# The last group's output weights in a buffer of their own, their splitting shared out anew, and the sum over partitions between the last products

**Trace summary.** The page is one execution under the profiler, slowest core; times in us unless marked ns, Lnnn a source line. Parts: engine busy times, 40 slices in busy tenths (PEclk is TensorE's granted clock), DMA queues, the critical chain, the costliest instruction groups (busy, mean ns, idle before and its releaser), DMA issues.

```text
span 388.2 us, 7844 instructions
## 1 busy us (share of the span) xinstructions
PE 376.6 (97%) x2673; PEld 273.5 (70%) x2673; DVE 290.8 (75%) x586; ACT 280.0 (72%) x491; POOL 140.8 (36%) x108
## 2 busy tenths in 40 slices
PE   7999999999999999998999999999999999999996
PEld 2758523223222238997999799999989999876785
DVE  0659788888895225896894988878695887988995
ACT  1241577888878623768986999699796989999822
POOL 0600100000000000055775777669584776661000
PEclk9999999999999999999999999999999999999999
DMA  7913597885430000699898796969969695370000
GB/s 232 413 38 64 104 366 240 276 313 137 135 115 3 0 2 2 223 405 409 306 388 331 247 378 230 405 260 343 385 241 373 233 370 217 100 333 0 0 2 27
DMA packets 12020, 83.90 MB, mean 216 GB/s; under 512 B 2672, under 2 KB 3824, under 8 KB 6112
## 3 DMA queue, kind: packets, MB, share of 16 engines
q1 hardware_dynamic: 11904, 83.54, 59.2%
q10 hardware_dynamic: 96, 0.10, 0.1%
HBM read 79.37 MB, written 0.33 MB: 205 GB/s over the span
## 4 chain that ended last, share of the span: by engine, by line
PE 78%; DVE 7%; DMA 6%; ACT 4%; issue 3%; POOL 1%; SPq 0%; POOLq 0%; ACTq 0%; DVEq 0%
PE ps L1248 25%; PE ps L1276 9%; PE ps L1074 8%; PE ps L1063 7%; PE ps L1040 7%; PE ps L1371 6%; DMA wo<-in_wout 5%; PE ps L1004 4%; PE ps L996 3%; PE ps L1329 3%; DVE arena_b L809 2%; ACT wo_high L574 2%; DMA arena_a<-in_ctx 1%; DVE yw_low L855 1%; PE ps L1313 1%
## 5 line engine op out<-in xcount | busy, mean ns | idle before, releaser
L721 DVE TENSOR_REDUCE small<-ps 128x1 f32<-128x1024 f32 x64 | 75.5, 1220 | 12.8 <-PE ps L1040 11.9
L438 POOL TENSOR_TENSOR wo_low<-wo,wo_high 128x1024 fp32r<-128x1024 f32 x30 | 71.1, 2392 | 30.8 <-DVE yw_low L855 15.5
L525 ACT ACTIVATE arena_a<-ps 128x512 f32<-128x512 f32 x128 | 67.3, 601 | 16.6 <-PE ps L1063 16.3
L1248 PE MATMUL ps<-xT,wg 128*128 128x128 f32 x576 | 67.1, 275 | 0.0
L1248 PEld LDWEIGHTS ps<-xT,wg 128*128 128x128 f32 x576 | 65.7, 192 | 0.0
L1248 PE MATMUL ps<-xT,wx 128*128 128x128 f32 x512 | 59.2, 276 | 0.0
L1248 PEld LDWEIGHTS ps<-xT,wx 128*128 128x128 f32 x512 | 57.8, 192 | 1.2 <-issue 1.2
L809 DVE SCALAR_TENSOR_TENSOR arena_b<-ps,cpar,arena_b 128x127 f32<-128x127 f32 (+2 forms) x168 | 44.3, 339 | 3.0 <-ACT arena_b L550 3.0
L574 ACT ACTIVATE wo_high<-wo 128x1024 fp32r<-128x1024 f32 x32 | 31.9, 1045 | 14.9 <-DMA wo<-in_wout 14.9
L432 POOL TENSOR_TENSOR arena_b<-arena_b,cscol 128x512 f32<-128x512 f32 x32 | 32.3, 1043 | 23.0 <-DMA arena_b<-cs_rows 23.0
L1063 PE MATMUL ps<-arena_b 98*128 98x512 bf16 x128 | 40.0, 382 | 0.5 <-ACT arena_a L525 0.5
(11 more groups left out here) (160 smaller groups left out, 621.7 us busy)
## 6 DMA issues: line engine op xcount, KB each, us to landing
wx<-in_wx SPq DMA_DIRECT2D x8, 2048.0 KB, 7.8
wg<-in_wg SPq DMA_DIRECT2D x8, 2048.0 KB, 8.9
wo<-in_wout SPq DMA_DIRECT2D x8, 2048.0 KB, 8.0
we<-in_we SPq DMA_DIRECT2D x8, 1024.0 KB, 10.2
arena_b<-cs_rows SPq DMA_DIRECT2D x8, 1024.0 KB, 8.3
arena_a<-in_ctx SPq DMA_DIRECT2D x2, 1024.0 KB, 12.6
wg<-in_wbc SPq DMA_DIRECT2D x1, 2048.0 KB, 11.3
wo<-in_wbc SPq DMA_DIRECT2D x1, 2048.0 KB, 8.9
```

The source lines that it names most:

```text
L438: pool.tensor_tensor(wo_l[:, 2 * q:2 * q + 2], wo_v[:, 2 * q:2 * q + 2], wo_h[:, 2 * q:2 * q + 2], ALU.subtract).then_inc(wol_ready, 1)
L525: act.activation(pb[:, b % 8], ps[:, score_bank(s, b), :], ACT.Exp, scale=SCALE).then_inc(probs, 1)
L721: dve.tensor_reduce(mx[:, c:c + 1], ps[:, 2 * (c % 2):2 * (c % 2) + 2, :], AX.XY, ALU.max).then_inc(row_maxed, 1)
L1248: last = pe.matmul(ps[:, banks + b // HB, P * (b % HB):P * (b % HB) + P], w[:, b, k], xT[:, k], start=k == 0, stop=k == KC - 1)
```

**Timings so far.**

| | before |
|---|---|
| median of 3 runs | 389.21 us (388.52 to 389.95) |
| the profiled execution: its own time | 390.23 us |
| its span in the trace | 388.2 us |
| TensorE busy | 376.6 us (97%) |
| VectorE busy | 290.8 us (75%) |
| ScalarE busy | 280.0 us (72%) |
| GpSimd busy | 140.8 us (36%) |
| load of one group's output weights, issue to landing (median) | 8.0 us |
| granted TensorE clock | 1.0 over the whole span |

**Computes.**

```python
def _L0_attn_ref(hidden_states, in_proj_w, conv_w, conv_b, dt_bias, D, norm_w, out_proj_w):
    ...
    y = _ssd(x.reshape(Bsz, S, NH, HD), Bm.reshape(Bsz, S, NG, SS), Cm.reshape(Bsz, S, NG, SS), D, dt, dt_bias)
    y = y.reshape(Bsz, S, INTER)
    yg = y * jax.nn.silu(gate)
    yg_g = yg.reshape(Bsz, S, NG, GROUP)          # NG = 8 groups of GROUP = 1024
    rstd = jax.lax.rsqrt(jnp.mean(jnp.square(yg_g), axis=-1, keepdims=True) + EPS)
    out = (yg_g * rstd).reshape(Bsz, S, INTER) * norm_w
    return out @ out_proj_w.T

def _L0_ffn_ref(x, W_gate, b_gate, W_e, b_e):
    logits = x @ W_gate + b_gate
    _, top_idx = jax.lax.top_k(logits, TOP_K)     # 2 of 8 experts
    y_all = jax.nn.relu(jnp.einsum('bsd,edh->bseh', x, W_e) + b_e)
    y = jnp.take_along_axis(y_all, top_idx[..., None], axis=2)
    return y.mean(axis=2)
x = x + _L0_xattn_ref(_layernorm(x), ctx_4096, ctx_4096, ...)
x = x + _L0_attn_ref(_layernorm(x), ...)
x = x + _L0_ffn_ref(_layernorm(x), ...)
```

**Patch.** The last group's output weights are loaded into the memory of experts 1 and 2 (`we[:, 1:3]`), right behind the load of the last gate weights and without a wait for the output product of the group before. Experts 1 and 2 are loaded into `wo` instead, when that product is done. GpSimd copies two of the four quarters of the last group's weights to `wo_h` and makes all four low quarters; ScalarE makes the other two high quarters, one behind each silu of the gate, and VectorE makes no low quarter any more. VectorE waits for each half of the gate by itself in the last group, and makes the second half of expert 0's low part ahead of the addition of the group before, and the second half of expert 1's behind the low part of x. TensorE's sum over partitions of the last group moves from behind the output products to the middle of the third of them. The filler products stay as they were.

```diff
@@ -160,8 +160,17 @@
 
 
         weo_h = wo_h[:, :, :].rearrange("p (s k) n -> p s k n", s=2)
-        wel_h = wo_l[:, :, :].rearrange("p (s k) n -> p s k n", s=2)
-        e_high = [(wex_h, weg_h, weo_h, wel_h)[p // 2][:, p % 2] for p in range(NE)]
+        e_high = [(wex_h, weg_h, weo_h, we_l[:, 1:3])[p // 2][:, p % 2] for p in range(NE)]
+        wo_v7 = we[:, 1:3].rearrange("p e k n -> p (e k) n")
+        wo_l7 = we_l[:, 1:3].rearrange("p e k n -> p (e k) n")
+        moved = wo[:, :].rearrange("p (s k n) -> p s k n", s=2, k=KC)
+        moved_l = wo_l[:, :, :].rearrange("p (s k) n -> p s k n", s=2)
+
+        def raw(e):
+            return moved[:, e - 1] if e in (1, 2) else we[:, e]
+
+        def low(e):
+            return moved_l[:, e - 1] if e in (1, 2) else we_l[:, e]
         wc_v = wo[:, :].rearrange("p (b k f) -> p b k f", b=GB, k=KC)
         wo_v = wo[:, :].rearrange("p (b n) -> p b n", b=GB)
 
@@ -320,7 +329,7 @@
             sp.dma_start(wgate[:], d["wgate"]).then_inc(ld_wdt, 16)
             sp.dma_start(wg[:], d["wbc"][0]).then_inc(ld_wg, 16)
             def load_expert(e, done):
-                sp.dma_start(we[:, e], d["we"][e]).then_inc(done, 16)
+                sp.dma_start(raw(e), d["we"][e]).then_inc(done, 16)
 
             sp.wait_ge(v_psum, 4)
             for i in range(SLOTS, KVH):
@@ -346,29 +355,28 @@
             sp.wait_ge(proj_psum, 4)
             sp.dma_start(wo_v, d["wout"][0]).then_inc(ld_wo, 16)
 
...
-            reload(NG - 1, last=True)
+            sp.dma_start(wo_v7, d["wout"][NG - 1]).then_inc(ld_wo7, 16)
+            sp.wait_ge(o_psum, NG - 1)
             for e in range(1, SLOTS):
                 load_expert(e, ld_we12)
             for h in range(2):
@@ -438,6 +446,18 @@
                 pool.tensor_tensor(wo_l[:, 2 * q:2 * q + 2], wo_v[:, 2 * q:2 * q + 2],
                                    wo_h[:, 2 * q:2 * q + 2], ALU.subtract).then_inc(wol_ready, 1)
 
+            def last_weights_high(q):
+                pool.tensor_copy(wo_h[:, 2 * q:2 * q + 2], wo_v7[:, 2 * q:2 * q + 2]).then_inc(woh_pool, 1)
+
+            def last_weights_low(q):
+
+                if q < 2:
+                    pool.wait_ge(woh_pool, q + 1)
+                else:
+                    pool.wait_ge(woh_ready, (NG - 1) * 4 + q - 1)
+                pool.tensor_tensor(wo_l7[:, 2 * q:2 * q + 2], wo_v7[:, 2 * q:2 * q + 2],
+                                   wo_h[:, 2 * q:2 * q + 2], ALU.subtract).then_inc(wol_ready, 1)
+
             def group_rstd(g):
                 pool.wait_ge(gvar_ready, g + 1)
                 pool.tensor_tensor(grstd, gvar, neghalf, ALU.pow).then_inc(grstd_ready, 1)
@@ -448,15 +468,22 @@
                     pool.wait_ge(ywl_ready, g * 2)
                     weights_low(g - 1, 2)
                     weights_low(g - 1, 3)
-                if not last:
+                if last:
+                    pool.wait_ge(ld_wo7, 16)
+                    pool.wait_ge(o_psum, NG - 1)
+                    last_weights_high(0)
+                else:
                     decay_differences(g + 1)
                 skip_term(g, first)
                 if not first:
                     pool.wait_ge(conv_step, g * 24 + 72)
                 conv_params(g + 3)
+                if last:
+                    last_weights_high(1)
                 if not first:
                     group_rstd(g - 1)
-                weights_low(g, 0)
+                if not last:
+                    weights_low(g, 0)
 
             pool.wait_ge(cs_step, 2)
             decay_differences(0, first=True)
@@ -465,7 +492,8 @@
             with pool.Fori(2, NG - 1) as g:
                 group(g)
             group(NG - 1, last=True)
-            weights_low(NG - 1, 1)
+            for q in range(4):
+                last_weights_low(q)
             group_rstd(NG - 1)
             rstd_of(2)
 
@@ -568,6 +596,11 @@
                 act.wait_ge(yg_ready, g * 2 + 2)
                 act.activation(sq, yg.rearrange("p b n -> p n b"), ACT.Square).then_inc(sq_done, 1)
 
+            def last_weights_high(q):
+                act.wait_ge(ld_wo7, 16)
+                act.wait_ge(o_psum, NG - 1)
+                act.activation(wo_h[:, 2 * q:2 * q + 2], wo_v7[:, 2 * q:2 * q + 2], ACT.Copy).then_inc(woh_ready, 1)
+
             def weights_high(g, qs):
                 act.wait_ge(ld_wo, g * 16 + 32)
                 for q in qs:
@@ -602,7 +635,7 @@
 
                 e = ORDER[p]
                 for h in range(2):
-                    act.activation(e_high[p][:, 2 * h:2 * h + 2], we[:, e, 2 * h:2 * h + 2],
+                    act.activation(e_high[p][:, 2 * h:2 * h + 2], raw(e)[:, 2 * h:2 * h + 2],
                                    ACT.Copy).then_inc(weh_ready, 1)
 
             def group(g, first=False, last=False):
@@ -627,9 +660,12 @@
                 for h in range(2):
                     act.wait_ge(gate_psum, g * 2 + h + 1)
                     act.activation(ps[:, 2 + h, :], ps[:, 2 + h, :], ACT.Silu).then_inc(sg_done, 1)
-                    if h == 0:
+                    if last:
+                        last_weights_high(2 + h)
+                    elif h == 0:
                         weights_high(g, (0,))
-                weights_high(g, (1, 2, 3))
+                if not last:
+                    weights_high(g, (1, 2, 3))
 
             group(0, first=True)
             with act.Fori(1, NG - 1) as g:
@@ -826,13 +862,13 @@
                                       ps[:, 6 + h, :].rearrange("p (g n) -> p g n", g=4),
                                       tri.unsqueeze(1).to_broadcast([P, 4, P]), ALU.mult).then_inc(cb_ready, 1)
 
-            def gated(g, first=False):
+            def gated(g, first=False, last=False):
 
                 dve.wait_ge(xd_ready, g + 1)
                 if not first:
                     dve.wait_ge(sq_done, g)
-                dve.wait_ge(sg_done, g * 2 + 2)
                 for h in range(2):
+                    dve.wait_ge(sg_done, g * 2 + (h + 1 if last else 2))
                     at = slice(HB * h, HB * h + HB)
                     dve.wait_ge(y_psum, g * 2 + h + 1)
                     dve.tensor_tensor(yg[:, at], ps[:, 4 + h, :].rearrange("p (b n) -> p b n", b=HB),
@@ -856,18 +892,12 @@
                                                         ALU.mult, ALU.subtract)
                     last.then_inc(ywl_ready, 1)
 
-            def weights_low(g, q):
-
-                dve.wait_ge(woh_ready, g * 4 + q + 1)
-                at = slice(2 * q, 2 * q + 2)
-                dve.tensor_tensor(wo_l[:, at], wo_v[:, at], wo_h[:, at], ALU.subtract).then_inc(wol_last, 1)
-
             def expert_low(p, hs=(0, 1)):
 
                 e = ORDER[p]
                 for h in hs:
                     dve.wait_ge(weh_ready, p * 2 + h + 1)
-                    dve.tensor_tensor(we_l[:, e, 2 * h:2 * h + 2], we[:, e, 2 * h:2 * h + 2],
+                    dve.tensor_tensor(low(e)[:, 2 * h:2 * h + 2], raw(e)[:, 2 * h:2 * h + 2],
                                       e_high[p][:, 2 * h:2 * h + 2], ALU.subtract).then_inc(wel_ready, 1)
 
             def group_variance(g):
@@ -903,7 +933,7 @@
                     sum_squares(g - 1, first=second)
                 times_dt(g, (0,))
                 if last:
-                    expert_low(0)
+                    expert_low(0, (0,))
                 for c in range(4):
                     dve.wait_ge(decay_done, g * 4 + c + 1)
                     dve.tensor_tensor(em[:, c], em[:, c], cbm[:, bass.ds(g, 1)].to_broadcast([P, 4, P]),
@@ -911,6 +941,8 @@
                 times_dt(g, (1,))
                 if not first:
                     group_variance(g - 1)
+                    if last:
+                        expert_low(0, (1,))
                     add_group(g - 1)
 
             group(0, first=True)
@@ -918,19 +950,18 @@
             with dve.Fori(2, NG - 1) as g:
                 group(g)
             group(NG - 1, last=True)
-            gated(NG - 1)
+            gated(NG - 1, last=True)
             operand_low(NG - 1)
-            for q in (2, 3):
-                weights_low(NG - 1, q)
             sum_squares(NG - 1)
             group_variance(NG - 1)
             add_group(NG - 1)
             dve.wait_ge(o_added, NG)
             layer_norm(2)
-            expert_low(1)
+            expert_low(1, (0,))
             dve.wait_ge(x_parts, 1)
             dve.tensor_tensor(x_l, ps[:, 6, :].rearrange("p (k n) -> p k n", k=KC), x_h,
                               ALU.subtract).then_inc(x_parts, 1)
+            expert_low(1, (1,))
             take_transposed(2, 6)
             expert_low(2)
 
@@ -1267,14 +1298,16 @@
                     for b in range(GB):
                         if n < 2 and b % HB == 0:
                             pe.wait_ge((ywh_ready, ywl_ready)[n], g * 2 + b // HB + 1)
-                        if n == 0 and b % 2 == 0:
-                            pe.wait_ge(woh_ready, g * 4 + b // 2 + 1)
```

(31 more changed lines are left out.)

**Estimate beforehand.** Bound by the hand-over between last group and expert layer: 1.25 us gained at the addition, about 1.05 left behind fillers and ScalarE's copies, plus about 0.25 from splitting the expert low, sum 1.3; 387.9 us, range 386.9 to 389.0.

**Outcome.** New time over old: 1.0143, so slower.

The changed kernel takes 395.11 us (median of 6 runs, 393.84 to 396.64) against 389.67 us of the kernel before (6 runs, 388.52 to 390.43): 1.0143 times as long, 95% interval 1.0118 to 1.0169. The profiled execution took 393.84 us, its span is 391.8 us.

What follows compares the result with a forecast made beforehand.

Steps and rivals of the forecast that it cites:

- GpSimd's lows: Last group's weights: GpSimd carries four lows of 2.35 us each and two copies estimated at 1.3 us each.
- 1.3 us to spare: GpSimd would end its lows near 353, about 1.3 us before the last is needed.
- The strongest way to the other side: Copies cost 2.4 us, lows 2.9 us beside VectorE; last low near 356.9, addition 1 us late, 390.2 us; no own chance.
- The scale was to be ready when the products end: Last group's addition to the residual: products end near 355.1 with the scale ready, so addition starts at about 355.15.
- The sum between the products: TensorE's sum over partitions, now between the last group's output products, costs about 0.3 us there.
- The high operand was to start 0.9 us sooner: Early load, two GpSimd copies and half an expert low moved back start the last group's high operand some 0.9 us sooner.
- the 1.25 of the prediction: Last group's addition to the residual starts at about 355.15 instead of 356.42, a gain of 1.25 us.

**Why the prediction was wrong.**

The prediction was 387.9 us (386.9 to 389.0), faster by 1.3 us; the kernel became 5.4 us slower (395.11 against 389.67 us, ratio 1.0143).

**The cause.** GpSimd makes all four low quarters of the last group's weights back to back. VectorE makes `yw_low`, the low part of the operand, at the same time, by small instructions that read two operands from SBUF. While a GpSimd instruction that reads SBUF runs, such an instruction doesn't get through; they take turns. The eight instructions take 7.37 us instead of 2.61, single ones 2.45 us instead of 0.34, each ending 0.1 to 0.2 us behind one of GpSimd's. The kernel before with only the two lows moved from VectorE to GpSimd took 393.98 us against 389.10, and the changed kernel without these two lows took 388.45 against 389.05. With all four lows, but GpSimd waiting for `yw_low` ahead of the third, the kernel took 390.52 us against 389.05, and `yw_low` 3.15 us. With each low made in two pieces of half the length a blocked instruction took 1.35 to 1.39 us, though five were blocked instead of three and the kernel took 394.58 us: the block follows the length of GpSimd's instruction, as it would not if the two shared a bandwidth. So neither the place of the data nor the copies, the early load or the moved sum make the loss.

**The step that failed.** The prediction priced GpSimd's lows by their own time, 2.35 us each, and had them end with 1.3 us to spare; what they do to VectorE beside them stood at nothing, so it took the low operand at its old speed. The low operand took 4.8 us more, and TensorE waited 3.90 us for it. The strongest way to the other side did name VectorE as a neighbour, but let GpSimd be the one that slows, and came to 390.2 us; it was VectorE that was blocked. The lows' length was right (9.44 us for four), the spare time was not: the lows stand behind the power that makes the previous group's scale, as in the kernel before, where they start at 345.02, and four from there end near 354.4, not 353. Measured from the start of the last gate products they ended at 18.66 us; a TensorE that wasn't late would want the last of them at about 18.7 (an estimate, from the trace without the two lows). They were in time, with nothing to spare.

**What the kernel before had shown.** Every group in its loop has GpSimd wait for `yw_low` before its third low. The first `yw_low` of the last group took 0.76 us beside a low that ended at 349.72, the next ones 0.34. Plainer still, two halves of an expert's low part, the same work on VectorE, took 1.22 us and 2.94 us; the second started beside GpSimd's product with two SBUF inputs, which ran to 340.24, and ended 1.1 us behind it:

```profile
337.24 1.22 DVE L870 TENSOR_TENSOR we_low<-we,we_high_x 128x1024 fp32r<-128x1024 f32 x1
...
337.50 2.74 POOL L420 TENSOR_TENSOR arena_b<-arena_b,par 128x1024 f32<-128x1024 f32 x1 [3.81 <-ACT arena_b L555]
...
338.38 2.94 DVE L870 TENSOR_TENSOR we_low<-we,we_high_x 128x1024 fp32r<-128x1024 f32 x1
```

**The clock.** The prediction had no term for it. TensorE had next to nothing to do from 350.2 to 354.1 us, its mean granted clock was 0.73 over the stretch from 350 to 354 and 0.53 over that from 354 to 359, so most of the late products ran at 1.2 GHz, eight in 3.78 us instead of 1.98. With sixteen filler products in the wait the clock stayed at 1.0 (2.4 GHz), the operand came as late as ever, and the kernel took 392.46 us: of the loss, the lower clock is 2.0 us in the trace and by the ratios to the kernel before (1.0143 and 1.0092), 2.65 us in the medians.

**The gains that were forecast.** The scale was to be ready when the products end, and it was: the addition started 0.11 us behind them instead of 1.30 us. The sum between the products was put at 0.3 us; with it the third set of eight products took 2.22 us instead of 1.98 at full clock, so 0.24 us. The high operand was to start 0.9 us sooner, and started where it did before, because the addition of the group before came later. Its scale waited for a power on GpSimd that took 1.46 us instead of 0.55, blocked by the half expert low that the change puts on VectorE at the same moment, and that half low itself (1.21 us) stands ahead of the addition. VectorE's idle time there is 0.44 us; how much each of the two costs no run shows.

With GpSimd's last two lows left out the addition started 0.70 us sooner instead of the 1.25 of the prediction, the trace was 1.03 us shorter from the last gate products on, and the medians differ by 0.60 us (ratio 0.9985, 0.9967 to 1.0003) where 1.3 us were forecast. The interval holds no gain at all and nearly all of the forecast one.

**The sum of it.** From the last gate products to the addition the changed kernel needs 5.5 us more: 4.2 us by which the low-operand products start late, 2.0 us for the lower clock and 0.5 us by which the products take longer at full clock (4.30 us with the fillers, 3.80 before; the moved sum is 0.24 of it), less 1.2 us for the scale that is ready. Behind the addition 0.4 us come back, so the trace is 5.1 us longer, the medians 5.4.

**What to carry to other kernels.**

When work moves from VectorE to GpSimd, look first at what VectorE has to do on the critical path in that time, and whether its instructions read two operands from SBUF: beside GpSimd work that reads SBUF too, the price of the move is then not GpSimd's time but up to one whole GpSimd instruction for each VectorE instruction, which here made 0.34 us into 2.45. A wait that seems needless, such as the one for `yw_low` in front of the third low, may be there to keep the two apart; putting it back took 4.6 us off the median (4.3 us by the ratios to the kernel before). It did not make the change a gain: the kernel was still 1.5 us slower than before. And where TensorE has a wait of some microseconds with products behind it, the lower clock afterwards belongs into the sum: here, behind 3.90 us of idle time, it added 2.0 us to the 4.2 us by which the products started late.

**What the runs showed of the hardware.**

- VectorE and GpSimd took turns by whole instructions when both had two SBUF inputs: with GpSimd instructions of 2.36 to 2.42 us a blocked VectorE instruction took 2.43 to 2.46 us, with GpSimd instructions of about 1.3 us 1.35 to 1.39 us.
- One SBUF input on GpSimd's side was enough: beside its copy a VectorE product of 128x512 with two SBUF inputs took 1.52 us instead of 0.68, and the copy 1.50 us instead of 1.04.
- It works the other way as well: a GpSimd instruction of 128x1 that takes 0.55 us took 1.46 us when it started inside a VectorE instruction of 1.21 us with two SBUF inputs.
- VectorE instructions with one operand in PSUM kept their 0.68 us beside the same GpSimd instructions.
- Cutting GpSimd's work in halves shortened each block and made more of them: the eight instructions took 7.33 us instead of 7.37, and GpSimd itself 10.20 us instead of 9.44.
